# The last group's LayerNorm statistics: row sums from the addition, squares about the mean on ScalarE, and a last tile in two halves

## The edit

In the last group the addition is written as a `scalar_tensor_tensor` that also returns each row's sum. A small DVE instruction makes minus the mean of it. ACT then takes the sum of (value - mean) squared over the 1,024 values with a Square that returns row sums, and ln and exp from that. `bn_stats`, `bn_aggr` and one of the two small products of the bias are gone. On ACT, the scaling of the tile before now stands ahead of the statistics of the present one. On DVE, the bias of the tile before stands ahead of the wait for the present product, and the addition of x comes one tile after its tile instead of two. The last tile is scaled, added to and stored in halves of 512.

```diff
+                if grp == NG - 1:
+                    r = tile % 4
+                    if tile >= 1:
+                        last_bias(tile - 1)
+                    v.wait_ge(S["p_cp"], T + 1)
+                    v.scalar_tensor_tensor(acc, acc, 1.0, part, op0=ALU.mult, op1=ALU.add,
+                                           accum_out=smf[:, r:r + 1]).then_inc(S["v_oa"], 1)
+                    v.drain()
+                    v.tensor_scalar(smf[:, 4 + r:5 + r], smf[:, r:r + 1], -1.0 / DM, None,
+                                    op0=ALU.mult).then_inc(S["v_sm"], 1)
+                    if tile >= 1:
+                        add_x1(tile - 1, 0, 1024)
+                    continue
...
-                if grp == NG - 1:
-                    r = tile % 4
-                    v.drain()
-                    stats(mvf[:, 2 * r:2 * r + 2], acc, 0).then_inc(S["v_sf"], 1)
-                    if tile >= 1:
-                        last_bias(tile - 1)
-                    if tile >= 2:
-                        add_x1(tile - 2)
             last_bias(NT - 1)
-            add_x1(NT - 2)
-            add_x1(NT - 1)
+            add_x1(NT - 1, 0, 512)
+            add_x1(NT - 1, 512, 1024)
...
             def last_rstd(tile):
                 r = tile % 4
-                a.wait_ge(S["v_sf"], tile + 1)
-                a.activation(rsf[:, r:r + 1], mvf[:, 2 * r + 1:2 * r + 2], AF.Ln, bias=EPS)
+                a.wait_ge(S["v_sm"], tile + 1)
+                a.activation(lnt[tile % 2][:, :], oacc[:, tile * 1024:(tile + 1) * 1024], AF.Square,
+                             bias=smf[:, 4 + r:5 + r], accum_out=smf[:, 8 + r:9 + r])
+                a.drain()
+                a.activation(rsf[:, r:r + 1], smf[:, 8 + r:9 + r], AF.Ln, bias=EPS, scale=1.0 / DM)
                 a.drain()
                 a.activation(rsf[:, 4 + r:5 + r], rsf[:, r:r + 1], AF.Exp,
                              scale=-0.5).then_inc(S["a_rf"], 1)
...
                 if T >= NSTR * 4 - NT:
                     tile = T % 16
+                    if tile >= 1:
+                        last_apply(tile - 1, 0, 1024)
                     last_rstd(tile)
-                    if tile >= 1:
-                        last_apply(tile - 1)
-            last_apply(NT - 1)
+            last_apply(NT - 1, 0, 512)
+            last_apply(NT - 1, 512, 1024)
...
             for k in range(NT):
                 s.wait_ge(S["v_fin"], k + 1)
+                if k == NT - 1:
+                    s.dma_start(AP(y_out, k * 128 * DM, [[DM, 128], [1, 512]]),
+                                oacc[:, k * 1024:k * 1024 + 512]).then_inc(S["dout"], 16)
+                    s.wait_ge(S["v_fin"], k + 2)
+                    s.dma_start(AP(y_out, k * 128 * DM + 512, [[DM, 128], [1, 512]]),
+                                oacc[:, k * 1024 + 512:k * 1024 + 1024]).then_inc(S["dout"], 16)
+                    continue
```

More of the change, by code:

```diff
@@ L42 @@
     "p_tc", "v_tc", "p_o", "a_o", "v_sh", "v_s2", "a_r2", "v_x1", "v_s3", "a_r3", "v_lt",
-    "p_tl", "a_tl", "p_rb", "v_rb", "p_ra", "a_ge", "p_cp", "v_oa", "v_sf", "a_rf", "v_nmf",
+    "p_tl", "a_tl", "p_rb", "v_rb", "p_ra", "a_ge", "p_cp", "v_oa", "v_sm", "a_rf", "v_nmf",
     "a_ap", "v_fin",
@@ L202, in build_nc @@
         cm2 = sb("cm2", (128, NT), F32)
-        mvf = sb("mvf", (128, 8), F32)
+        smf = sb("smf", (128, 12), F32)
         rsf = sb("rsf", (128, 12), F32)
-        tmf = sb("tmf", (128, 4), F32)
         kc_run = sb("kc_run", (128, 8), F32)
@@ L1116, in vector_program, with add_x1 @@
             out_norm(7)
-            def add_x1(tile):
+            def add_x1(tile, h0, h1):
                 r = tile % 4
-                acc = oacc[:, tile * 1024:(tile + 1) * 1024]
-                v.wait_ge(S["a_ap"], tile + 1)
+                c = tile * 1024
+                v.wait_ge(S["a_ap"], tile + 1 if tile < NT - 1 else tile + h0 // 512 + 1)
                 v.wait_ge(S["dxr%d" % r], 16 * (tile // 4 + 1))
-                v.tensor_tensor(acc, acc, x1t[r][:, :], op=ALU.add).then_inc(S["v_fin"], 1)
+                v.tensor_tensor(oacc[:, c + h0:c + h1], oacc[:, c + h0:c + h1], x1t[r][:, h0:h1],
+                                op=ALU.add).then_inc(S["v_fin"], 1)
             def last_bias(tile):
@@ L1128, in last_bias @@
                 v.wait_ge(S["a_rf"], tile + 1)
-                v.tensor_tensor(tmf[:, r:r + 1], mvf[:, 2 * r:2 * r + 1], rsf[:, 4 + r:5 + r], op=ALU.mult)
-                v.drain()
-                v.scalar_tensor_tensor(rsf[:, 8 + r:9 + r], tmf[:, r:r + 1], -1.0, cm2[:, tile:tile + 1],
-                                       op0=ALU.mult, op1=ALU.subtract).then_inc(S["v_nmf"], 1)
+                v.scalar_tensor_tensor(rsf[:, 8 + r:9 + r], smf[:, 4 + r:5 + r], rsf[:, 4 + r:5 + r],
+                                       cm2[:, tile:tile + 1], op0=ALU.mult,
+                                       op1=ALU.subtract).then_inc(S["v_nmf"], 1)
             for T in range(NSTR * 4):
@@ L1434, in last_rstd, with last_apply @@
                              scale=-0.5).then_inc(S["a_rf"], 1)
-            def last_apply(tile):
+            def last_apply(tile, h0, h1):
                 r = tile % 4
-                acc = oacc[:, tile * 1024:(tile + 1) * 1024]
+                acc = oacc[:, tile * 1024 + h0:tile * 1024 + h1]
                 a.wait_ge(S["v_nmf"], tile + 1)
@@ L1511, in sync_program @@
                     s.dma_start(x1t[k % 4][:, :], tok(x1_dr, k + 4)).then_inc(S["dxr%d" % (k % 4)], 16)
-            s.wait_ge(S["dout"], 16 * NT)
+            s.wait_ge(S["dout"], 16 * (NT + 1))
         def gpsimd_program(g):
```

## The computation

```
x = x + layernorm(attention(layernorm(x)))
x = x + layernorm(ffn(layernorm(x)))

layernorm(x) = (x - mean(x)) / sqrt(var(x) + eps)        # over the 1024 values of a token, no weights

ffn(x):  y = einsum('btri,hrij->bthrj', x by rails, rail_maker)
         z = einsum('bthrj,hrkj->bthrk', y, rail_up_proj)
         out = gelu(z) @ w_cproj.T                       # 16384 -> 1024
```

## Baseline

| | before |
|---|---|
| time, median of 3 runs | 1561.55 us (1561.17 to 1585.83) |
| the profiled execution's own time | 1565.07 us |
| its span, slowest core (core 1) | 1563.1 us |
| spans of the eight cores | 1554.5 to 1563.1 us |
| busy: PE / DVE / ACT | 1465.1 / 764.3 / 686.3 us |

### Profiler output for the unedited kernel

How to read it: one execution, slowest core, us unless ns; L and a number is a source line. 1 busy time by engine, 2 the same in 40 slices (tenths; PEclk the granted TensorE clock), 3 DMA queues, 4 the chain that set the end, 5 groups by cost and what they waited for, 6 DMA issues and landing times.

```text
span 1563.1 us, 26755 instructions; the slowest of 8 cores (1554.5 to 1563.1 us)
## 1 busy us (share of the span) xinstructions
PE 1465.1 (94%) x9864; PEld 743.4 (48%) x9864; DVE 764.3 (49%) x1194; ACT 686.3 (44%) x1069; POOL 53.1 (3%) x87
## 2 busy tenths in 40 slices
PE   3899989999999959899999999999999999999995
PEld 2566665566666534343444444444444444444442
DVE  3466536777777765732333333333333333333388
ACT  2577776777677634522222222222222222222275
POOL 2000000000000001100000000000000000000000
PEclk9899999999999979999999999999999999999998
DMA  9911101322321654417033033033033033033046
GB/s 169 188 58 56 55 28 42 109 89 76 96 99 64 122 166 147 162 55 108 1 54 55 1 54 55 1 55 55 0 55 55 1 55 54 1 55 54 1 145 232
DMA packets 45166, 114.24 MB, mean 73 GB/s; under 512 B 3921, under 2 KB 6097, under 8 KB 45009
## 3 DMA queue, kind: packets, MB, share of 16 engines
q0 software_dynamic: 30176, 69.51, 22.0%
q1 hardware_dynamic: 14866, 43.02, 8.2%
HBM read 129.59 MB, written 26.21 MB: 100 GB/s over the span
## 4 chain that ended last, share of the span: by engine, by line
PE 81%; DMA 4%; DVEq 4%; ACT 3%; DVE 3%; issue 3%; ACTq 1%; POOL 0%; POOLq 0%
PE psB L757 51%; PE psP L342 10%; PE psP L382 7%; PE psP L521 3%; PE psZ L731 2%; DMA wv_bf<-wqkvT 2%; DVEq L1162 2%; PE psPt L314 2%; PE psP L386 1%; PE psF L408 1%; DMA wc<-wcT 1%; DMA xt<-x_own 1%; DVE st L785 1%; DVEq L787 1%; PE psS L459 1%
## 5 line engine op out<-in xcount | busy, mean ns | idle before, releaser
L757 PE MATMUL psB<-wc,h 128*128 128x512 bf16 x4096 | 912.7, 380 | 7.7 <-DVE oacc L1146 3.9
L757 PEld LDWEIGHTS psB<-wc,h 128*128 128x128 bf16 x4096 | 390.0, 98 | 492.6 <-issue 45.7
L1146 DVE TENSOR_TENSOR oacc<-oacc,psB 128x1024 f32<-128x1024 f32 x240 | 293.0, 1221 | 540.5 <-PE psB L757 540.5
L1318 ACT ACTIVATE h<-psZ 128x1024 bf16<-128x1024 f32 x128 | 131.1, 1024 | 621.4 <-PE psZ L731 621.2
L382 PE MATMUL psP<-wv_bf,xT 128*128 128x512 bf16 x512 | 134.2, 387 | 10.4 <-DMA wv_bf<-wqkvT 10.4
L1319 ACT ACTIVATE h<-psZ 128x1024 bf16<-128x1024 f32 x128 | 130.2, 1017 | 0.0
L342 PE MATMUL psP<-xT,wk_bf 128*128 128x256 bf16 x1024 | 126.5, 276 | 2.1 <-DVE xT L806 2.0
L342 PEld LDWEIGHTS psP<-xT,wk_bf 128*128 128x128 bf16 x1024 | 98.4, 99 | 18.4 <-issue 6.3
L1188 ACT ACTIVATE zK<-psP,bqkv_sb 128x256 bf16<-128x256 f32 x128 | 53.4, 471 | 39.9 <-PE psP L342 39.7
L521 PE MATMUL psP<-wout_bf,ctxT 128*128 128x512 bf16 x256 | 65.6, 380 | 4.9 <-ACT zQ L1188 3.8
L382 PEld LDWEIGHTS psP<-wv_bf,xT 128*128 128x128 bf16 x512 | 44.8, 99 | 49.3 <-issue 16.7
(11 more groups left out here) (136 smaller groups left out, 1115.3 us busy)
## 6 DMA issues: line engine op xcount, KB each, us to landing
wc<-wcT POOLq DMA_DIRECT2D x16, 2048.0 KB, 15.4
xl<-x_carry SPq DMA_DIRECT2D x16, 512.0 KB, 5.0
xl<-x_own SPq DMA_DIRECT2D x16, 512.0 KB, 4.2
ao_dr<-ao SPq DMA_DIRECT2D x32, 256.0 KB, 2.0
ai<-ao_dr POOLq DMA_DIRECT2D x16, 512.0 KB, 5.7
xt<-x_own POOLq DMA_DIRECT2D x16, 512.0 KB, 5.3
x_dr<-xt POOLq DMA_DIRECT2D x16, 512.0 KB, 3.3
y_out<-oacc SPq DMA_DIRECT2D x16, 512.0 KB, 2.9
```

The costliest lines, as they stand in the source:

```text
L757: m = t.matmul(psB[:, c:c + 512], hb[st % 3][:, cc * 512 + tt * 128:cc * 512 + tt * 128 + 128], wcb[grp % 2][:, cc * 1024 + oh * 512:cc * ...
L1146: v.tensor_tensor(acc, acc, part, op=ALU.add).then_inc(S["v_oa"], 1)
L1318: a.activation(hb[st % 3][:, b * 2048:b * 2048 + 1024], psZ[:, 0:1024], AF.Gelu)
```

## Forecast, written ahead of the run

DVE set the last group's pace before; after, DVE and ACT would go in lockstep, ACT the busier. Terms 14 - 2 - 1.5 made it about 11 us slower: 1572 us predicted, range 1563 to 1578.

## On the chip

The kernel now needs 0.65% more time.

| | before | after |
|---|---|---|
| time, median, runs on one chip | 1561.55 us | 1572.75 us |
| after / before, 95% interval | | 1.0065 (1.0048 to 1.0083) |
| span of the profiled execution | 1563.1 us | 1571.3 us |
| busy: PE / DVE / ACT | 1465.1 / 764.3 / 686.3 us | 1469.7 / 742.7 / 706.5 us |

The change makes the kernel 0.65%, about 10 us, slower. All times and ratios here leave out the runs that fell into a slower state of the chip, such as one of 1585.83 us among the four of the kernel before. DVE has 22 us less to do and ACT 20 us more.

The account below looks back on a forecast made before the run.

Parts of the forecast that it names:

- DVE set the pace before, and its saving would not count: Last group: DVE's additions came every 4.31 us; about 1.7 us of statistics a tile leaves DVE but becomes waiting.
- A pair would take about 11.2 us: Last group, two tiles with a GELU: ACT's loads, GELU, scalings, Squares, ln and exp plus 0.7 us waiting, against 8.6 before.
- the Square was put at the scaling's 1.23 us: ACT, last group: a Square over 1,024 values was estimated at 1.23 us, two Squares a pair at 2.5.
- Six pairs add some 14 us: Last group, the six pairs of tiles that still have a GELU: some 14 us added, the first pair less.
- The last four tiles at 3.75 us each give back 2: Last four tiles of the last group: about 3.75 us each instead of 4.31, giving back 2 us.
- Behind the last addition, the halves and the missing statistics save 1.5: From the last addition to the end, 10.5 us before: halves and missing statistics save about 1.5 us.
- The other side: Last group, rival: ACT's work fits behind PE's products, tiles come at 3.6 to 3.7 us, about 1551 us; no separate chance.
- The loads were priced by their rows: ACT, each pair with a GELU: two table loads were counted at 2.6 us together.

## Looking back

### Why the prediction was right

It gave 1572 us, with a range of 1563 to 1578; 1572.75 us was measured. The main cause of the slowdown is the one it named: in the last group, DVE's next addition now waits for ACT's exp, and ACT's list between two exps has grown by the Square and holds two table loads for each pair of tiles that still has a GELU. A pair takes 10.91 us instead of 8.63, and the 12 tiles from the first to the 13th addition 63.9 us instead of 50.9. That the number came out within 1 us is partly luck: the prediction's terms add up to 10.5 us (14 - 2 - 1.5), those of the profiled executions to 8.9 (13.1 - 2.2 - 2.0), and the runs of the kernel before lie between 1561.17 and 1564.7 us.

- *DVE set the pace before, and its saving would not count.* Right. DVE lost about 22 us of work in all, but stood idle 18.8 us waiting for ACT's exp, and PE's wait for additions grew from 3.9 to 14.1 us.
- *A pair would take about 11.2 us, 10.5 of it ACT's work and 0.7 waiting.* Right, a little high. With the old order put back and the Square kept, where ACT waits for next to nothing, a pair took 10.13 us: that is ACT's work. The other 0.8 us is then the lockstep's; with the change ACT was idle for 0.86 us of each pair (busy 10.05 of 10.91). One term was taken apart too coarsely: the Square was put at the scaling's 1.23 us, and it is 1.15 us plus a read of its sum of 0.19 us that overlaps it in part.
- *Six pairs add some 14 us.* They added 13.1.
- *The last four tiles at 3.75 us each give back 2.* Their additions came 3.59 us apart, and the three distances gave back 2.2.
- *Behind the last addition, the halves and the missing statistics save 1.5.* The end became 2.0 us shorter, but the reason was only half told: it takes the new order too. With the halves and the missing statistics kept and the old order put back, the end took 10.3 us, next to the 10.5 before; with the halves and the new order kept and the statistics put back on DVE, 9.3. What the halves save alone is not shown.
- *The other side: ACT's work fits behind PE's products, 1551 us.* It does not, because of the loads and the order. With Identity in the places of ln and exp, so that ACT never changes its table (and 1/sqrt(var + eps) is not computed), a pair still took 8.26 us; with the old order as well, PE waited for nothing, a pair took 7.34 us and the kernel 1553.85 us. This rival priced to within 3 us what the loads and the order keep away.

What the prediction did not see is that two causes cover each other. It wrote as if the lockstep mattered because ACT is the busier engine. But with the statistics put back on DVE and only the new order kept, a pair still took 10.05 us and the kernel 1570.68 us: in lockstep no engine has to be full (ACT was busy for 7.7 us of that pair, DVE for 8.3). And with the order put back and only the Square kept, a pair took 10.13 us. Either one alone lengthens a pair by about 1.5 us; taking away one cures the pair only in part. In the whole time they differ: the order undone gave back 7.0 us, the Square undone 2.1 us. With the old order the first four additions still came at PE's pace (11.2 us from the first to the fourth, against 15.2 with the statistics back), and the last tiles, which have no GELU and no loads, came 2.9 us apart; with the statistics back on DVE these took 4.3 us each, as before.

The loads were priced by their rows, 1.283 us each, and the run without them (Identity for ln and exp) gave back 14.8 us for 11, 1.35 us each. The Trainium skill, "ScalarE: Activation LUTs", section "What ACT_TABLE_LOAD costs", gives the same 1283 ns for the load but adds a drain and counts about 2.66 us for every switch. By that figure of the Trainium skill 11 switches would have cost about 29 us, an estimate. This case's measurement decides for half of it, and in the timeline the next ACT instruction starts 1.29 us after the load does (1507.90 and 1509.19). The same section of the Trainium skill says that each pointer operand of one value per partition adds about 93 ns to an ACTIVATE. The rows come near, 78 ns apart, with 1148 ns for the Square (bias by pointer) and 1226 ns for the scaling before the change (bias and scale by pointer), though the two differ also in the row sums and in the type written, and no run here tells these apart.

### What to carry to other kernels

Before work is moved to an engine that looks idle, add up that engine's list for one round of the loop, table loads included, and compare the sum with the round: here ACT, 44% busy over the kernel before, came to have 10.1 us of work with the Square where a round had been 8.6 us. Look also at where a wait stands in each in-order list: putting the consumer of another engine's result ahead of the next independent piece of work makes a chain of two lists that had overlapped, and that cost as much per pair as the extra work did. If a statistic must go to ACT beside a GELU, the first thing to win is the change of tables: leaving it out was worth 14.8 us here, more than the whole change lost. That is what there is to win and not a way to win it: the kernel without loads left out 1/sqrt(var + eps).

### What the runs showed of the hardware

PE's clock fell twice in the last group of the kernel after, where one matmul of 512 columns takes 394 ns in the mean; in the kernel before and the four experiments it takes 379. The stages of one core of the kernel after, with the granted clock (the columns are us, busy time of PE, PEld, DVE, ACT and POOL with counts, granted clock, DMA share, GB/s):

```profile
1505.00:1516.00 11.00, 7.53 (x36) 3.09 (x36) 5.57 (x11) 10.14 (x15) 0.00 (x0) 1.00 0.64 194
1516.00:1527.00 11.00, 9.08 (x36) 3.59 (x36) 5.56 (x11) 10.14 (x15) 0.00 (x0) 0.84 0.64 192
1527.00:1538.00 11.00, 7.55 (x36) 3.09 (x36) 5.28 (x11) 9.85 (x15) 0.00 (x0) 1.00 0.60 188
1538.00:1549.00 11.00, 8.53 (x32) 3.38 (x32) 5.57 (x11) 10.14 (x15) 0.00 (x0) 0.84 0.65 193
```

```profile
1518.80:1520.80 2.00, 2.00 (x7) 0.66 (x5) 1.51 (x4) 1.98 (x2) 0.00 (x0) 0.50 0.92 285
```

```profile
1505.90 7.20 PE L756 MATMUL psB<-wc,h 128*128 128x512 bf16 x32 [2.90 <-DVE oacc L1144]
...
1538.92 8.53 PE L756 MATMUL psB<-wc,h 128*128 128x512 bf16 x32 [3.38 <-DVE oacc L1144]
```

In two stages the mean is 0.84, and inside the first of them there are 2 us at 0.50, the level of 1.2 GHz. Both follow a wait of PE of 3.38 us, after which 32 matmuls took 8.75 us (the row at 1516.81 in the section on the result) and 8.53 us, against 7.20 us behind the wait of 2.90 us before them. It cost nothing here: PE waited for DVE's next addition again in both rounds (1.83 and 2.38 us), and both took 10.91 us, as the round at the full clock before them did (10.90 us).
